# Weight splitting shared between ScalarE and POOL, and head loops written out, in an attention block with expert projections

**Profiler page.** The page is one execution under the profiler, slowest core; times in us unless marked ns, Lnnn a source line. Parts: engine busy times, 40 slices in busy tenths (PEclk is TensorE's granted clock), DMA queues, the critical chain, the costliest instruction groups (busy, mean ns, idle before and its releaser), DMA issues.

```text
span 3226.7 us, 58976 instructions
## 1 busy us (share of the span) xinstructions
PE 2913.7 (90%) x20307; PEld 1657.5 (51%) x20307; DVE 2083.8 (65%) x4489; ACT 1023.9 (32%) x2243; POOL 834.3 (26%) x704
## 2 busy tenths in 40 slices
PE   2778886999999898999899999999999999989988
PEld 1434444564646454646454555555555454555544
DVE  7676575666665756575757575757575757575774
ACT  1222443232323322332323232323232323232354
POOL 6000103414040505050505050505050505050430
PEclk9888998999999999999999999999999999999999
DMA  3221126111111212121202020202020202020244
GB/s 109 75 62 56 59 69 141 45 48 47 46 49 44 59 34 59 33 63 29 69 23 73 21 72 20 72 21 72 20 72 21 72 20 79 14 79 14 85 91 120
DMA packets 94430, 182.13 MB, mean 56 GB/s; under 512 B 8450, under 2 KB 56118, under 8 KB 94012
## 3 DMA queue, kind: packets, MB, share of 16 engines
q1 hardware_dynamic: 46170, 120.90, 12.6%
q10 hardware_dynamic: 43794, 41.93, 5.5%
q0 software_dynamic: 4176, 15.49, 2.4%
HBM read 161.00 MB, written 22.40 MB: 57 GB/s over the span
## 4 chain that ended last, share of the span: by engine, by line
PE 73%; DVE 13%; issue 6%; ACT 4%; DVEq 2%; DMA 1%; ACTq 0%; POOL 0%; SPq 0%; POOLq 0%
PE ps L1658 25%; PE ps L1692 21%; PE ps L1677 7%; PE ps L1755 5%; PE ps L1740 2%; PE ps L1741 2%; PE ps L1832 2%; PE ps L1721 2%; DVE v L1071 2%; DVE h_hi L880 1%; DVEq L553 1%; ACT pT L1401 1%; PE ps L1529 1%; PE ps L1810 1%; DVE mx L1092 1%
## 5 line engine op out<-in xcount | busy, mean ns | idle before, releaser
L1658 PE MATMUL ps<-wo_hi,og_hi 128*128 128x512 f16 x1312 | 498.7, 380 | 2.6 <-DVE arena L1177 1.3
L1658 PE MATMUL ps<-wo_hi,og_lo 128*128 128x512 f16 x1312 | 498.0, 380 | 0.0
L1658 PE MATMUL ps<-wo_lo,og_hi 128*128 128x512 f16 x1312 | 497.6, 379 | 0.0
L1692 PE MATMUL ps<-wqkv_hi,xT_hi 128*128 128x512 f16 x1280 | 490.9, 384 | 0.0
L1692 PE MATMUL ps<-wqkv_lo,xT_hi 128*128 128x512 f16 x1280 | 490.6, 383 | 0.0
L1692 PE MATMUL ps<-wqkv_hi,xT_lo 128*128 128x512 f16 x1280 | 490.0, 383 | 0.0
L671 POOL TENSOR_SCALAR wo_hi<-stage 128x1024 f16<-128x1024 f32 x68 | 78.9, 1160 | 1582.7 <-PE ps L1658 1582.6
L1099 DVE TENSOR_TENSOR pT<-p,pT 125x500 f16<-125x500 f32 x400 | 358.6, 902 | 161.0 <-ACT pT L1401 159.8
L1399 ACT ACTIVATE p<-ps,consts 125x500 f32<-125x500 f32 x400 | 270.7, 677 | 364.2 <-PE ps L1741 280.5
L1069 DVE TENSOR_TENSOR vprod<-ps,gv 125x512 f32<-125x512 f32 x160 | 110.3, 690 | 424.3 <-PE ps L1692 424.2
L1383 ACT ACTIVATE vt<-v 125x64 f16<-125x64 f32 x160 | 41.0, 257 | 896.5 <-DVE v L1071 896.5
(11 more groups left out here) (266 smaller groups left out, 5371.6 us busy)
## 6 DMA issues: line engine op xcount, KB each, us to landing
stage<-wqkv SPq DMA_DIRECT2D x128, 320.0 KB, 3.0
go_b<-goT_dram ACTq DMA_DIRECT2D x160, 250.0 KB, 4.3
stage<-wo SPq DMA_DIRECT2D x64, 512.0 KB, 3.8
xb<-x SPq DMA_DIRECT2D x20, 448.0 KB
a_dram<-h_hi SPq DMA_DIRECT2D x10, 560.0 KB
h_lo<-a_dram SPq DMA_DIRECT2D x10, 560.0 KB
x_dram<-xb SPq DMA_DIRECT2D x10, 500.0 KB
x_dram<-rowvecs POOLq DMA_DIRECT2D x10, 500.0 KB, 21.7
```

The lines of the kernel that those rows point to most:

```text
L1658: last = pe.matmul(ps[:, 6 + half, :], o_part_[:, j % 2, k, a, :], w_part[:, k, half * HALF:(half + 1) * HALF], start=(k == 0 and o_part_ ...
L1692: last = pe.matmul(ps[:, values_bank(i), :], x_part[:, k, i, :], w_part[:, k, 2 * P:WQKV], start=(k == 0 and x_part is xT_hi and w_part is ...
```

**Timings so far.**

| | before |
|---|---|
| median of 3 runs | 3220.37 us (3213.52 to 3228.55) |
| the profiled execution: its own time, span | 3228.54 us, 3226.7 us |
| busy: TensorE, VectorE, ScalarE, POOL | 90%, 65%, 32%, 26% |
| one head, from its first projection to the next head's | 1322.81 to 1479.69 us |
| 1322 to 1396 us of it (74 us): TensorE, VectorE, ScalarE, POOL busy | 74.0, 38.9, 17.7, 0.0 us |
| 1396 to 1453 us (57 us) | 49.0, 43.8, 19.6, 42.0 us |
| 1453 to 1479 us (26 us) | 26.0, 19.6, 11.4, 1.2 us |
| POOL in this head: high halves, scalings, subtractions | 11.9, 10.7, 20.7 us |

**Task.**

```python
D, H, P, E, K, F = (1024, 16, 64, 8, 2, 512)
def _moe_attn(x, Wq, Wk, Wv, Wo, Wsel_v, Wsel_o):
    q = _rope(jnp.einsum('bsd,hdp->bhsp', x, Wq))
    k = _rope(jnp.einsum('bsd,hdp->bhsp', x, Wk))
    gv = _gate(x, Wsel_v)
    v = jnp.einsum('bsd,bhse,hedp->bhsp', x, gv, Wv)
    att = jax.nn.softmax(jnp.einsum('bhsp,bhtp->bhst', q, k) / np.sqrt(P), axis=-1)
    o = jnp.einsum('bhst,bhtp->bhsp', att, v)
    go = _gate(x, Wsel_o)
    return jnp.einsum('bhsp,bhse,hepd->bsd', o, go, Wo)
src = src + _moe_attn(src, Wq, Wk, Wv, Wo, Wsel_v, Wsel_o)
```

**Change tried.** The head loops of TensorE, VectorE and ScalarE are written out for all 16 heads (POOL and SyncE keep theirs). For the 12 chunks of a head's weights, ScalarE now makes the high half and the scaling in place, as steps of its own in the common list, and POOL only subtracts. The steps of the four output chunks stand between the score steps of the first query tiles, those of the next head's eight projection chunks from the third pair of query tiles on. The first head's projection weights were already split in this way.

```diff
-            order += max_(1) + values(6)
-            order += sc(1, 0, 1) + rough(4) + values(7) + sc(1, 2, 3) + rough(5) + values(8) + max_(2) + sc(1, 4)
+            order += split(0) + max_(1) + values(6)
+            order += sc(1, 0, 1) + split(1) + rough(4) + values(7) + sc(1, 2, 3) + split(2) + rough(5) + values(8) + max_(2) + sc(1, 4) + split(3)
             order += values(9) + [("scores", 2, 0), ("scores", 2, 1)] + rough(6) + weigh(0)
             order += [("weights", 2, 0)]
-            order += turn_out(0) + [("weights", 2, 1)] + rough(7) + sc(2, 2) + weigh(1) + sc(2, 3) + out_(0, 0) + sc(2, 4)
-            order += out_(0, 1) + max_(3) + turn_out(1) + out_(0, 2) + out_(0, 3)
-            order += sc(3, 0, 1) + out_(1, 0) + rough(8) + sc(3, 2, 3) + weigh(2) + out_(1, 1) + rough(9) + sc(3, 4)
-            order += out_(1, 2) + max_(4) + turn_out(2) + out_(1, 3)
-            order += sc(4, 0, 1) + out_(2, 0) + sc(4, 2, 3) + weigh(3) + sc(4, 4) + out_(2, 1) + turn_out(3) + out_(2, 2)
+            order += turn_out(0) + [("weights", 2, 1)] + rough(7) + sc(2, 2) + split_next(0) + weigh(1) + sc(2, 3) + out_(0, 0)
+            order += sc(2, 4) + split_next(1) + out_(0, 1) + max_(3) + turn_out(1) + out_(0, 2) + split_next(2) + out_(0, 3)
+            order += sc(3, 0, 1) + out_(1, 0) + split_next(3) + rough(8) + sc(3, 2, 3) + weigh(2) + out_(1, 1) + rough(9) + sc(3, 4)
+            order += split_next(4) + out_(1, 2) + max_(4) + turn_out(2) + split_next(5) + out_(1, 3)
+            order += sc(4, 0, 1) + split_next(6) + out_(2, 0) + sc(4, 2, 3) + weigh(3) + sc(4, 4) + split_next(7) + out_(2, 1)
+            order += turn_out(3) + out_(2, 2)
             order += weigh(4) + out_(2, 3) + turn_out(4)
...
             def split_projections(h):
                 for c in range(KD):
-                    pool.wait_ge(w_in[c % 2], 16 * (n_chunks // 2 * h + c // 2 + 1))
-                    split(wqkv_hi[:, c, :], wqkv_lo[:, c, :], stage[:, c % 2, 0:WQKV], w_split,
-                          SPLIT * n_chunks * h + SPLIT * c, split_gate)
+                    pool.wait_ge(w_split, SPLIT * n_chunks * h + SPLIT * c + 2)
+                    pool.tensor_tensor(wqkv_lo[:, c, :], stage[:, c % 2, 0:WQKV], wqkv_hi[:, c, :], ALU.subtract)\
+                        .then_inc(w_split, 1)
 
             def split_outputs(h):
 
-                pool.wait_ge(o_ready, PER_HEAD * h + LATE)
                 for c in range(KD, n_chunks):
-                    pool.wait_ge(w_in[c % 2], 16 * (n_chunks // 2 * h + c // 2 + 1))
-                    split(wo_hi[:, c - KD, :], wo_lo[:, c - KD, :], stage[:, c % 2, :], w_split,
-                          SPLIT * n_chunks * h + SPLIT * c, split_gate)
+                    pool.wait_ge(w_split, SPLIT * n_chunks * h + SPLIT * c + 2)
+                    pool.tensor_tensor(wo_lo[:, c - KD, :], stage[:, c % 2, :], wo_hi[:, c - KD, :], ALU.subtract)\
+                        .then_inc(w_split, 1)
...
-            with dve.Fori(0, H // UNROLL) as g:
-                for q in range(UNROLL):
-                    h = UNROLL * g + q
+            for h in range(H):
...
+                def high_projections(c):
+
+                    if c == 0:
+                        act.wait_ge(values_ready, NT * (h + 1))
+                    act.wait_ge(w_in[c % 2], 16 * ((KD + PAIRS) // 2 * (h + 1) + c // 2 + 1))
+
+                    before = SPLIT * (KD + PAIRS) * (h + 1) + SPLIT * c
+                    act.wait_ge(w_split, before)
+                    staged = stage[:, c % 2, 0:WQKV]
+                    act.activation(wqkv_hi[:, c, :], staged, ACT.Copy, scale=SW).then_inc(w_split, 1)
+                    act.wait_ge(w_split, before + 1)
+                    act.activation(staged, staged, ACT.Copy, scale=SW).then_inc(w_split, 1)
+
+                def high_outputs(c):
+
+                    if c == KD:
+                        act.wait_ge(o_ready, PER_HEAD * h + LATE)
+                    act.wait_ge(w_in[c % 2], 16 * ((KD + PAIRS) // 2 * h + c // 2 + 1))
+
+                    before = SPLIT * (KD + PAIRS) * h + SPLIT * c
+                    act.wait_ge(w_split, before)
+                    act.activation(wo_hi[:, c - KD, :], stage[:, c % 2, :], ACT.Copy, scale=SW).then_inc(w_split, 1)
+                    act.wait_ge(w_split, before + 1)
+                    act.activation(stage[:, c % 2, :], stage[:, c % 2, :], ACT.Copy, scale=SW).then_inc(w_split, 1)
...
                     if what == "turn outputs":
                         gated(j)
+                    if what == "split" and n >= KD:
+                        high_outputs(n)
+                    if what == "split" and n < KD and h + 1 < H:
+                        high_projections(n)
```

**After the run.** The edit saved 2.5% of the run time.

The changed kernel took 3140.55 us (median of 4 runs, 3139.16 to 3141.18) against 3223.34 us (median of 4) of the kernel before in the same job: ratio 0.9746, 95% interval 0.9721 to 0.9771, or 83 us less. The profiled execution spans 3139.4 us.

A forecast was written before the change was run, and what follows sets the result against it. TensorE was taken to set the pace where the change acts, waiting there for VectorE, which POOL partly delays. 29 us of waits + 7 us of loop returns - 2 us for ScalarE = 34 us off 3220: 3186 us, range 3148 to 3220.

The forecast's parts named there:

- Faster: Whole kernel: faster by over 0.5%, chance 0.68; within 0.5%, chance 0.19; slower, chance 0.13.
- The size, 34 us of 3220: Whole kernel: 29 us of shorter waits plus 7 us of loop returns minus 2 us for ScalarE, giving 3186 us.
- VectorE is held up by POOL in the value stretch: Low halves of the values: one took 1.27 us instead of 0.21, ending 0.07 us after POOL's simultaneous 1.40 us subtraction.
- POOL's two scalings (the high half and the scaling in place) go and the subtractions stay: Weight chunks: POOL loses 22.6 of its 43.9 us per head, shortening TensorE's waits for VectorE by 1.8 us per head.
- 0.8 us per head off the maxima and the normalisation: TensorE's waits for the row maxima and the normalisation behind them: about 0.8 us less in each of 16 heads.
- 1.0 us per head off the values: TensorE's wait for the low half of the values, 35.5 us in all: 1.0 us less in each of 16 heads.
- The three returns of the loop, 7 us: Top of the head loop: three returns cost 7.0 us of issue, which go.
- ScalarE's share, 22 us per head for 2 us in all: ScalarE's 24 more instructions per head, some 22 us, mostly hidden behind matmuls: charged 0.1 us per head, 2 us.
- The way to the other side that I named, 3 us of new waits per head: Last 43 us of a head: projection splits take ScalarE to 80% busy, delaying exponentials; time would be about 3235 us.

**Why the prediction was wrong in size and in part of its cause.**

**Main cause.** VectorE's low halves of the softmax weights, in the stretch where TensorE waits for the row maxima, no longer meet POOL's work on the output chunks, above all its 2.1 us subtraction. Before, four of them took 1.18, 1.48, 1.07 and 2.45 us, and TensorE waited 2.5 us per head for the maxima. After, they take 0.68 us each and that wait is 0.3 us. What counts is the moment, not how much POOL does. With the head loops written out, POOL alone, with all its work of before but the subtraction held back until the pair of low halves is done and the projection chunks put later, took 3133.8 us (3218.1 us before in that job). Its low halves of the weights were stretched elsewhere, to 0.814 us on average over the kernel, and that cost nothing that showed. The changed kernel with the subtraction moved onto the low halves, no work added, took 3195.3 us.

**Faster: right. The size, 34 us of 3220: wrong.** It was 83 us, and 3140.6 us lies below the range of 3148 to 3220 us.

**VectorE is held up by POOL in the value stretch: right.** I read it from one instruction of 1.27 us beside a 1.40 us subtraction. (POOL's work in that head adds up to 43.3 us by its three rows, not to the 43.9 us that I wrote.) Extra POOL work that reads SBUF, put into the changed kernel, raised the low halves of the weights from 0.697 to 0.778 us, and work of the same count that only writes left them there.

**It helps because POOL's two scalings (the high half and the scaling in place) go and the subtractions stay: wrong, and the step that failed.** The two did their part before, 1.2 of the 3.5 us by which the four low halves were too long, but they did not have to go: with POOL alone making all three instructions at another moment the kernel took 3133.8 us, the whole gain. With 28 more reads per head, which brought POOL back to 830 us of busy time, the changed kernel took 3144.7 us, 4 us more. The larger part, 2.3 us, was the subtraction's, which the change keeps. I did not ask when each remaining subtraction would run. ScalarE works in order, so its scalings, and with them the release of POOL's subtraction, now follow a pair of exponentials; the subtraction starts 1.4 us after the pair of low halves is done.

**0.8 us per head off the maxima and the normalisation: mis-sized.** The wait for the maxima alone lost 2.2 us, from 2.5 to 0.3 us. The two lines that said so were in the trace: pairs of low halves of 2.61 and 3.58 us, where an undisturbed pair is over in 1.82 us, right ahead of the maxima. I had looked at the values' instruction only. The normalised outputs behind the maxima gave almost nothing: TensorE's wait for them went from 20.6 to 19.7 us in all.

**1.0 us per head off the values: right in size.** It went from 2.2 to 1.1 us. The reason, later projection chunks, is one of two ways to it: they gave 1.1 us by themselves, and with only the output chunks on ScalarE and the projection chunks as early as before it was 1.2 us.

**The three returns of the loop, 7 us: right as far as it can be seen.** The 7.0 us of waits at the loop's top are gone, and the written-out loops alone gave a ratio of 0.9968 (0.9940 to 0.9997), about 8 us with an interval of 1 to 19 us.

**ScalarE's share, 22 us per head for 2 us in all: too cheap.** The new instructions took 0.74 us (640 columns) and 1.06 us (1024 columns), a little less than my estimates of 0.8 and 1.2 us, and ScalarE's busy time in a head rose by 18 us. TensorE's wait for the exponentials rose from 9.0 to 19.6 us in all, so they cost about 11 us. The run in which POOL alone did the work at the right moment had 9.4 us of that wait, and its heads took mostly 152.7 us against 153.5 us. ScalarE's help was a means of timing and no gain in itself. The way to the other side that I named, 3 us of new waits per head, did not come about: in the last 44 us of a head ScalarE was busy 29.8 us, 68% and not 80%.

**The clock: missing from the sum.** Before, 9 of 15 intervals between heads ran at a mean granted clock of 0.98 or less and took 159.2 to 163.0 us, where the full-clock ones took 156.8 to 157.7 us (159.5 and 159.6 us with a return to the top of the loop). After, only the first did. By difference this is 29 of the 87 us between the first and the last head's start. Later projection chunks by themselves took 30 us off the kernel with written-out loops (3227.0 to 3196.6 us) while a head stayed at the 157 us of a full-clock head before. So a part of the gain comes with a clock that falls less, on top of the shorter waits. It does not follow from the length of the waits alone: with the subtraction moved back onto the low halves TensorE waited 7.5 us per head, almost as long as before, and the mean clock was 0.99 or 1.00 in 14 of 15 intervals. Why the clock fell less there is open.

In sum: 51 us are 3.4 us per head at full clock, 7 us the loops, 29 us the clock. I had 1.8 us per head, 7 us and nothing.

**What to carry to other kernels.**

When VectorE instructions with two SBUF inputs are slower at some places than at others, lay the two timelines side by side and look at which POOL instruction overlaps each stretched one, on the path that sets the pace first. The cure can be a wait: hold POOL's longest reading instruction back until VectorE turns to operands in PSUM. And where work moves to an engine that works in order, ask what its completions will now release, and when; that can be worth more than the work moved.

**What the hardware showed that I had not expected.**

- In these traces the two engines wait for each other almost by whole instructions, and whoever starts first wins. Each of the four low halves that met POOL before, whenever it had started, ended 0.52 to 0.54 us after POOL's instruction, where it takes 0.68 us alone. With a start 0.04 us behind a low half, POOL's 2.13 us subtraction became 2.62 us; the second low half of the pair, which came 1.1 us later, took 2.07 instead of 0.68 us.
- POOL's writes did not matter: 432 fills of 0.63 us each left VectorE's low halves at 0.697 us and the time at 3140.6 us, where as many reads of 0.84 us made it 3144.7 us and the low halves 0.778 us.
- The clock did not fall each time. Two heads before, in the same 10 us of their stage and then the next 5 us (columns as above):

```profile
1256.00:1266.00 10.00, 7.33 (x41) 3.86 (x41) 6.06 (x11) 1.91 (x5) 2.77 (x3) 1.00 0.07 27
1266.00:1271.00 5.00, 3.42 (x40) 3.23 (x40) 2.98 (x8) 1.16 (x2) 4.22 (x6) 0.66 0.37 86
1417.00:1427.00 10.00, 7.33 (x41) 3.86 (x41) 6.06 (x11) 1.91 (x5) 2.69 (x3) 1.00 0.07 26
1427.00:1432.00 5.00, 3.32 (x49) 2.65 (x49) 4.30 (x11) 1.25 (x2) 4.10 (x5) 1.00 0.37 83
```

TensorE had been busy 7.33 of 10 us in both, in the same instructions; then one was granted 0.66 (a mix of the levels 2.4 and 1.2 GHz) and the other 1.00. What decides between them no run here shows. With 4.6 us of waits in a head (after) instead of 8.0 us (before), the mean clock was 1.00 in 13 of 15 intervals; with 7.5 us (the subtraction moved onto the low halves) it was still 1.00 in 10.
